# Toeplitz rows loaded from two DRAM copies of K, masked mean on TensorE, mixing matrix on ScalarE

**Trace summary.** One profiled execution on the slowest core, in us unless ns is written; L12 is line 12 of the kernel. 1 busy time (PEld: TensorE's weight loads), 2 busy tenths in 40 slices (PEclk: granted clock), 3 DMA queues, 4 the chain that ended last, 5 costly groups with the idle time before them and its releaser, 6 DMA issues.

```text
span 169.6 us, 2106 instructions
## 1 busy us (share of the span) xinstructions
PE 134.7 (79%) x699; PEld 108.8 (64%) x699; DVE 133.5 (79%) x244; ACT 63.6 (38%) x104; POOL 83.4 (49%) x91
## 2 busy tenths in 40 slices
PE   0287998419543999999966734999999999999991
PEld 0123117419533999999955734888888888888891
DVE  0599999999999999799999999999693334434441
ACT  0352216313471246276673644920611121111132
POOL 8077871999990099989997769920000000000000
PEclk9999999999965699999999995599999999999999
DMA  1599973029109346733730000000003221113333
GB/s 15 118 291 379 393 245 62 0 55 310 27 3 223 145 156 221 241 123 132 239 136 0 0 0 0 0 0 4 0 0 124 87 102 62 62 62 120 130 121 124
DMA packets 14587, 19.12 MB, mean 113 GB/s; under 512 B 5570, under 2 KB 5730, under 8 KB 14578
## 3 DMA queue, kind: packets, MB, share of 16 engines
q1 hardware_dynamic: 13006, 18.64, 33.1%
q10 hardware_dynamic: 1572, 0.36, 1.1%
HBM read 14.47 MB, written 4.54 MB: 112 GB/s over the span
## 4 chain that ended last, share of the span: by engine, by line
PE 54%; DVE 38%; issue 3%; DMA 3%; SPq 0%; DVEq 0%
PE psC L960 14%; PE psC L972 9%; PE psC L975 9%; PE psC L979 9%; DVE pm L497 3%; DVE xT L732 3%; DVE fU L497 3%; DVE nrm L725 3%; DVE quant L766 3%; DMA lns<-in_L_cond_scale_log_dram 3%; DVE quant L772 2%; DVE x_lo L787 2%; DVE quant L765 2%; DVE tU L678 2%; DVE w_in L780 2%
## 5 line engine op out<-in xcount | busy, mean ns | idle before, releaser
L960 PE MATMUL psC<-xT,toep 128*128 128x256 f32 (+3 forms) x256 | 41.6, 326 | 8.8 <-DVE xT L702 4.7
L960 PEld LDWEIGHTS psC<-xT,toep 128*128 128x128 f32 x256 | 39.2, 200 | 11.4 <-issue 5.2
L845 DVE SCALAR_TENSOR_TENSOR y_lo<-psC,gate,y_hi 128x512 fp32r<-128x512 f32 (+1 forms) x17 | 12.1, 718 | 23.6 <-ACT y_hi L478 23.6
L347 POOL TENSOR_TENSOR fU<-xT,mask 128x512 f32<-128x512 f32 x16 | 23.1, 1442 | 13.7 <-DVE xT L732 12.2
L972 PE MATMUL psC<-mt_hi,x_hi 128*128 128x512 f32 (+1 forms) x68 | 24.1, 397 | 0.0
L478 ACT ACTIVATE y_hi<-psC,gate 128x512 fp32r<-128x512 f32 (+1 forms) x17 | 11.0, 664 | 34.4 <-PE psC L979 34.1
L975 PE MATMUL psC<-mt_lo,x_hi 128*128 128x512 f32 (+1 forms) x68 | 23.6, 384 | 0.0
L354 POOL TENSOR_TENSOR tV<-fU 128x256 f32<-128x256 f32 x16 | 19.3, 1208 | 1.3
L453 ACT COPY toep<-hank 128x1024 f32<-128x1024 f32 x15 | 15.5, 1042 | 10.3 <-PE psC L960 10.3
L979 PE MATMUL psC<-mt_hi,x_lo 128*128 128x512 f32 (+1 forms) x68 | 17.2, 380 | 0.0
L972 PEld LDWEIGHTS psC<-mt_hi,x_hi 128*128 128x128 f32 x68 | 13.5, 201 | 2.7
(11 more groups left out here) (217 smaller groups left out, 236.5 us busy)
## 6 DMA issues: line engine op xcount, KB each, us to landing
hank<-kpad SPq DMA_DIRECT2D x16, 512.0 KB, 3.8
xrows<-in_x_dram SPq DMA_DIRECT2D x16, 256.0 KB, 8.3
out_dram<-osb SPq DMA_DIRECT2D x8, 256.0 KB, 2.4
out_dram<-quant SPq DMA_DIRECT2D x8, 256.0 KB, 2.4
w_in<-in_L_cond_weight_dram SPq DMA_DIRECT2D x1, 1024.0 KB, 8.3
wsel_dram<-wsel SPq DMA_DIRECT2D x1, 256.0 KB, 3.6
wrows<-wsel_dram SPq DMA_DIRECT2D x4, 64.0 KB, 2.4
lb<-in_L_cond_lora_B_dram ACTq DMA_DIRECT2D x1, 128.0 KB, 4.1
```

The lines of the kernel that those rows point to most:

```text
L347: g.tensor_tensor(mtmp.rearrange("p (n h b) -> p n h b", h=2, b=GB), pair, mask2[:, :, :].rearrange("p c (g b) -> p (c g) b", b=GB).unsque ...
L845: v.scalar_tensor_tensor(y_lo[:, g % 4, part], psC[(g + step) % NB][:, part], gate[:, g:g + 1], y_hi[:, g % 4, part].bitcast(F32), ALU.mul ...
L960: last = m.matmul(psC[i % 4][:, o:o + n], toep[:, i % NSLOT, j, d * P:(d + 1) * P], xh[:, 0:n // GB, :], start=(d == 0), stop=(d == NC - 1 ...
```

**Timings so far.**

| | value |
|---|---|
| median of 3 runs | 170.68 us (170.58 to 170.69) |
| span of the profiled execution | 169.6 us |
| TensorE busy | 134.7 us (79%) |
| VectorE busy | 133.5 us (79%) |
| ScalarE busy | 63.6 us (38%) |
| GpSimd busy | 83.4 us (49%) |
| chain of waits, by engine | PE 54%, DVE 38%, issue 3%, DMA 3% |

**Computes.**

```python
# L0: K[h, l] = 2 Re sum_n Ct[h, n] exp(dtA[h, n] l); causal convolution of every row with K (by FFT)
y = irfft(rfft(x, 2 * L) * rfft(K, 2 * L))[..., :L] + x * D[:, None]
x = x + y * (arange(L) < length_conv[:, None])[:, None, :]
# L1: masked mean of each row, 5-tap convolution over the channels, gate
m = einsum('bet,bt->be', x, arange(L) < length_gate[:, None]) / length_gate[:, None]
x = x + x * sigmoid(conv1d(m, conv_w))[:, :, None]
# L2: weight plus LoRA delta, scaled by groups of 128, searched in the codebook, straight through
normalized = (weight + delta) / scale
w = (cb[searchsorted(thresholds, normalized)] - normalized) + normalized
x = x + x @ (w * scale + delta).T
# L3: a 32 x 32 matrix for each batch, chosen by the condition
x = x + einsum('bct,bcd->bdt', x, weights[condition])
```

**Patch.** K is written to DRAM twice, unreversed and padded in front, and each channel of a pair is read back by a DMA directly into `toep`: 64 rows from each copy, with a row stride of -1 element. There are 6 buffers for pairs where there were 3, and ScalarE's reversing copy is gone. The masked mean is made by TensorE in 32 matmuls, with the gate's mask (`until`) as the stationary operand and `x_hi` and `x_lo` as the moving one; VectorE takes the diagonals, and the five taps, in 64 partitions, and a small matmul spreads the gates to the partitions. GpSimd's masking and folding and VectorE's adding of halves go. The mixing matrix's identity is added to the condition's weights at the start; its high and low parts are expanded by eight ScalarE activations. GpSimd adds the LoRA delta to the weight and normalizes it, after the kernel factors are done; before, it added earlier and VectorE normalized. Transposes and copies of x are also put in another order around the sines and the two halves of K.

```diff
-POOL_LOWER = (0,)
+POOL_LOWER = (13, 15)
+NSLOT = 6
+X_BEFORE_SIN, X_BEFORE_K, X_BETWEEN = 3, 5, 2
+X_ON_DVE = (7, 9, 11, 13, 15)
...
-        kpad = nc.dram_tensor("kpad", [H, PAD], F32, kind="Internal")
+        kpad = nc.dram_tensor("kpad", [2, H, PAD], F32, kind="Internal")
...
-            return bass.AP(kpad, 2 * i * PAD, [[1, P], [PAD, 2], [1, L]])
+        def toeplitz_rows(h):
+
+            return bass.AP(kpad, h * PAD + P, [[H * PAD - P // 2, 2], [-1, P // 2], [1, L]])
...
                 if i >= NSLOT:
-                    sp.wait_ge(S["turned"], i - NSLOT + 1)
-                sp.dma_start(hank[:, i % NSLOT, :, :], hankel_rows(i)).then_inc(in_hank[i % NSLOT], 16)
+                    sp.wait_ge(S["conv_done"], i - NSLOT + 1)
+                for j in range(2):
+                    sp.dma_start(toep[:, i % NSLOT, j, :], toeplitz_rows(2 * i + j)).then_inc(in_toep[i % NSLOT], 16)
...
             pool.wait_ge(S["delta_sb"], 4)
+            pool.wait_ge(S["kfac"], 2)
+            pool.wait_ge(S["scale_ready"], 1)
             for t in range(4):
                 g.tensor_tensor(w_in[:, t, :], w_in[:, t, :], dlt[:, t, :], ALU.add).then_inc(S["raw_ready"], 1)
...
+                g.tensor_tensor(nrm[:, t, :].rearrange("p (g k) -> p g k", k=P), w_in[:, t, :].rearrange("p (g k) -> p g k", k=P),
+                                inv_scale[:, 4 * t:4 * t + 4].unsqueeze(2).to_broadcast([P, 4, P]), ALU.mult).then_inc(S["nrm_ready"], 1)
...
-                g.tensor_tensor(mhalf[:, i % 4, :], mtmp[:, 0:half], mtmp[:, half:], ALU.add).then_inc(S["mhalf_ready"], 1)
...
-                    a.copy(toep[:, i % NSLOT, :, :], hank[:, i % NSLOT, :, ::-1]).then_inc(S["turned"], 1)
...
+            for part, whole in ((w_hi, g_hi), (w_lo, g_lo)):
+                for b in range(GB):
+                    last = a.activation(whole[:, :, b:P:GB], part[:, :, :].bitcast(F32), ACT.Copy, scale=own[:, b:b + 1])
...
-                v.tensor_tensor(dst, h2[:, 0], h2[:, 1], ALU.add).then_inc(S["mhalf_used"], 1)
...
+            def sums_out(k):
...
+                link(v.tensor_reduce(total[:, k * H // 4:(k + 1) * H // 4], diag[:, :, :], AX_X, ALU.add))
...
+            for k in range(1, TAPS):
+                last = v.scalar_tensor_tensor(taps[:, :], mean[:, k:k + H], cwt[0:B, k:k + 1], taps[:, :], ALU.mult, ALU.add)
...
+            def sums(k):
+                pe.wait_ge(S["masks"], 1)
+                pe.wait_ge(S["mt_lo_sb"], k + 1)
+                for part in (x_hi, x_lo):
+                    for c in range(NC):
+                        last = m.matmul(sum_banks[k][:, :], until[:, c, :, :].rearrange("p k b -> p (k b)"),
+                                        part[:, c, :, k * H // 4:(k + 1) * H // 4, :].rearrange("p g h b -> p g (h b)"),
+                                        start=(part is x_hi and c == 0), stop=(part is x_lo and c == NC - 1))
+                last.then_inc(S["sums"], 1)
+
+            pe.wait_ge(S["lo_ready"], NPAIR)
+            for k in range(4):
+                sums(k)
             for c in range(NC):
...
                 for g in range(NB):
                     upper_lower(g, c)
```

More of the change, by code:

```diff
@@ L78, in cond_resid_kernel @@
         cin = sb("cin", [P, N, 2])
-        drow = sb("drow", [1, H, RS])
+        drow = sb("drow", [1, H])
         dcol = sb("dcol", [1, H])
-        last_a = sb("last_a", [P, AS])
+        first_a = sb("first_a", [P, AS])
         cb = sb("cb", [P, NCODE])
@@ L142, in cond_resid_kernel @@
         keep = sb("keep", [P, NC, B], I32)
-        mask2 = sb("mask2", [P, NC, B])
+        until = sb("until", [P, NC, 2, B], F32R)
         linv = sb("linv", [P, B])
@@ L146, in cond_resid_kernel @@
         x_lo = sb("x_lo", [P, NC, NG, H, GB], F32R)
-        with nc.sbuf_tensor("toep", [P, NSLOT, 2, L], F32) as toep:
-            hank = spent("hank", [P, NSLOT, 2, L])
+        toep = spent("toep", [P, NSLOT, 2, L])
         y_hi = sb("y_hi", [P, 4, L], F32R)
@@ L151, in cond_resid_kernel @@
         osb = sb("osb", [P, 4, L])
[L152 to L159, removed]
+        diag = sb("diag", [B, H // 4, B])
+        total = sb("total", [B, H])
+        lown = sb("lown", [B, B])
+        linv_own = sb("linv_own", [B, 1])
+        mean = sb("mean", [B, H + TAPS - 1])
+        taps = sb("taps", [B, H])
+        gate_b = sb("gate_b", [B, H])
+        spread = sb("spread", [B, H, GB])
+        group = sb("group", [B, NG])
         out_slots = [osb[:, i, :] for i in range(4)] + [quant[:, i, :] for i in range(4)]
-        gsum = sb("gsum", [P, NG])
-        gmean = sb("gmean", [P, NG])
-        gth = sb("gth", [P, NG])
+        gth = sb("gth", [B, H])
         gate = sb("gate", [P, NG])
@@ L168, in cond_resid_kernel @@
         wrows = sb("wrows", [P, NG, H])
-        gmat = spent("gmat", [P, NG, P])
+        w_hi = sb("w_hi", [P, NG, H], F32R)
+        w_lo = sb("w_lo", [P, NG, H], F32R)
         g_lo = sb("g_lo", [P, NG, P], F32R)
@@ L174, in cond_resid_kernel @@
             "consts pool_chain par_chain thr_chain dve_chain dve_loop "
-            "drow_ready tV_ready pad_written k_written tanh_in tanh_done trig_in trig_done params params_T par_ready mags "
-            "sinV_in sinU_in sin_done kfac kfac_v k_done ksb_ready scale_ready raw_ready "
+            "drow_ready wall_ready tV_ready pad_written k_written tanh_in tanh_done trig_in trig_done params params_T par_ready mags "
+            "sinV_in sinU_in sin_done kfac kfac_v k_done ksb_ready scale_ready raw_ready nrm_ready "
             "lbT_done lbT_sb delta_done delta_sb sel_oh sel_done sel_sb sel_written sel_loaded "
-            "xt_done slot_ready slot_done turned_first turned conv_done conv_used mhalf_ready mhalf_used "
-            "weff wT_done mt_hi_sb mt_lo_sb ste_ready scaled masks own_ready slots_sb masked gmat_ready g_hi_ready g_lo_ready hi_ready lo_ready ymean gsum_ready gmean_ready chan gate_th gated y_hi_sb o_sb_act "
+            "xt_done slot_ready slot_done conv_done conv_used "
+            "weff wT_done mt_hi_sb mt_lo_sb ste_ready scaled masks own_ready slots_sb w_hi_sb w_lo_sb g_ready hi_ready lo_ready "
+            "sums sums_sb gate_in gate_th spread_ready spread_done gated y_hi_sb o_sb_act "
             "y_done y_sb o_done o_sb").split()}
@@ L183, in cond_resid_kernel @@
         in_x = [sem(f"in_x{i}") for i in range(NG)]
-        in_hank = [sem(f"in_hank{i}") for i in range(NSLOT)]
+        in_toep = [sem(f"in_toep{i}") for i in range(NSLOT)]
         stored = [sem(f"stored{i}") for i in range(8)]
@@ L191, in cond_resid_kernel @@
         wT_banks = (psX[0], psX[1], psA, psB)
-        mean_banks = (psX[0], psX[1], psA, psB)
+        sum_banks = (psX[0], psX[1], psA, psB)
         o_banks = (psX[0], psX[1], psA, psB)
@@ L225, in _ @@
             sp.wait_ge(S["consts"], 1)
-            sp.dma_start(kpad[:, L:PAD], zpad[:, :]).then_inc(S["pad_written"], 16)
+            for half in range(2):
+                sp.dma_start(kpad[half, :, 0:P], zpad[:, :]).then_inc(S["pad_written"], 16)
             sp.wait_ge(S["sel_sb"], 2)
@@ L233, in _ @@
                              ).then_inc(S["sel_loaded"], 16)
-            sp.wait_ge(S["pad_written"], 16)
+            sp.wait_ge(S["pad_written"], 32)
             for i in range(NPAIR):
                 if i % (NPAIR // 2) == 0:
-                    sp.wait_ge(k_written[i // (NPAIR // 2)], 16)
+                    sp.wait_ge(k_written[i // (NPAIR // 2)], 32)
                 if i >= NSLOT:
-                    sp.wait_ge(S["turned"], i - NSLOT + 1)
-                sp.dma_start(hank[:, i % NSLOT, :, :], hankel_rows(i)).then_inc(in_hank[i % NSLOT], 16)
+                    sp.wait_ge(S["conv_done"], i - NSLOT + 1)
+                for j in range(2):
+                    sp.dma_start(toep[:, i % NSLOT, j, :], toeplitz_rows(2 * i + j)).then_inc(in_toep[i % NSLOT], 16)
             for g in range(NG):
@@ L275, in _ @@
             g.tensor_scalar(phase_rad[:, :], pcol[:, :], float(N), 0.25 * TWO_PI, ALU.is_lt, ALU.mult)
-            g.tensor_scalar(last_a[:, :], ramp[:, 0:AS], float(AS - 1), None, ALU.is_equal).then_inc(S["consts"], 1)
-            link(g.memset(drow[:, :, :], 0.0))
+            g.tensor_scalar(first_a[:, :], ramp[:, 0:AS], 0.0, None, ALU.is_equal)
+            g.memset(mean[:, :], 0.0).then_inc(S["consts"], 1)
             pool.wait_ge(S["in_d"], 16)
-            g.tensor_scalar(drow[:, :, 0], dcol[:, :], 1.0, None, ALU.add).then_inc(S["drow_ready"], 1)
+            g.tensor_scalar(drow[:, :], dcol[:, :], 1.0, None, ALU.add).then_inc(S["drow_ready"], 1)
+            pool.wait_ge(S["in_wall"], 16)
+            g.tensor_scalar(wall[:, 0:H * H:H + 1], wall[:, 0:H * H:H + 1], 1.0, None, ALU.add).then_inc(S["wall_ready"], 1)
             pool.wait_ge(S["in_cond"], 16)
@@ L284, in _ @@
             g.tensor_scalar(onehot[:, :], condf[:, :], pcol[0:NK, 0:1], None, ALU.is_equal).then_inc(S["sel_oh"], 1)
[L286 to L296, removed]
             g.memset(magV[:, :, 0:1], 1.0)
```

(219 more changed lines are left out.)

11 lines of the change are left out of this document (removed).

**Effect.** The kernel now needs 68.4% more time.

The changed kernel takes 287.73 us (median of 4 runs, 286.54 to 287.99) against 170.65 us (170.58 to 170.69): a ratio of 1.684, 95% interval 1.680 to 1.688. The profiled execution took 287.59 us, its span is 284.3 us.

A forecast was written before the change was run, and what follows sets the result against it. It took VectorE as the bound up to about 104 us, then TensorE, with TensorE's convolution the limit after the change: 170.7 - 17 + 5.5 = 159, or 157.5 us with shorter kernel factors before K; range 151.5 to 164 us.

The forecast's parts named there:

- the earlier start: Start of the convolution: some 6 us earlier, since VectorE no longer normalizes; thresholds with it, limited by GpSimd's normalizing, say 5 us.
- VectorE's shorter work: In the convolution: VectorE loses the halves, 6.0 us; straight-through adds fall 3.4 us, eight operations like them and threshold passes 5 us.
- 17 of some 18 us: Convolution: savings together about 18 us, of which TensorE's convolution, then itself the limit, lets perhaps 17 through.
- rows that can't feed the convolution: Strongest way to slower: direct row loads keep the convolution's end at 104 us or later; 176 us; chance of slower 0.08.
- 6.0, 3.4, 5 and 5 us: Convolution savings: halves gone, straight-through adds, the eight operations like them with threshold passes, and the earlier start with its thresholds.
- The net of everything but the loads: Whole kernel: 17 us off, 5.5 us added in the last stage, and shorter kernel factors before K, from 170.7 to 157.5 us.
- the straight-through adds: VectorE in the convolution: with GpSimd emptied from about 48 us on, these adds fall by 4 x 0.85 = 3.4 us.
- The eight adds and subtractions like them and the threshold passes: VectorE in the convolution: these operations fall by an estimated 5 us with GpSimd emptied.
- The last stage: After the convolution: 32 matmuls for sums cost 7.3 us, less some 1.8 us for transposes; net cost about 5.5 us.

**Why the prediction was wrong.**

**The main cause.** The change reads each channel's 128 rows as 2 blocks of 64, one from each copy of K, and the outermost dimension of such a load bounds how many of the 16 DMA engines carry it. In the changed kernel the loads ran at a DMA share of 0.13 and 50 GB/s, as much as two engines at 25 GB/s each; 32 loads of 256 KB take 168 us so, and the convolution's last pair started at 209.3 us. With 32 loads of the same size read as 16 blocks of 8 rows out of one copy and nothing else altered, the share rose to as much as 1.01 and the kernel took 162.5 us in place of 287.7 us; these are not the rows that the convolution needs, so this shows the time alone. With four blocks the loads ran at a share of 0.27 and 100 GB/s and the kernel took 204.6 us. The kernel before, with its forward rows in two blocks and nothing else of the change but the second copy of K, took 280.3 us.

The Trainium skill states this rule in "DMA: Bandwidth & Descriptors", section "Why a DMA increments its semaphore by 16 and not by 1": the number of engines is the largest k up to 16 that divides the slowest dimension other than 1 of both access patterns. The measured shares of 0.13 for 2 blocks, 0.27 for 4 and up to 1.01 for 16 agree with it. By that rule the diff's `[H * PAD - P // 2, 2]` in front could have been read as two engines, without any trace.

**The step that failed.** The prediction took the earlier start and VectorE's shorter work, 17 of some 18 us, through to the end of the convolution, with TensorE's convolution "then itself the limit". That took for granted that the row loads keep up, and its sum has no term for them. What limited the convolution was the wait for its rows: TensorE stood idle for 91.3 us in it, and the last pair's rows landed at 209.1 us. The failure was named, as rows that can't feed the convolution, but priced as if the convolution ended at its old 104 us, which gave 176 us and a chance of 0.08. Nothing read from the trace supported that time; two engines at a 16th each of the 393 GB/s that the profile of the kernel before shows at its peak would have given 171 us of loading from 36 us on, and with a last stage of 65.6 + 5.5 us an end near 278 us.

**What held, seen with the loads in 16 blocks.** This variant measured what the rest of the change does. Most terms were nearly right, though as listed (6.0, 3.4, 5 and 5 us) they make 19.4 us where the prediction counted about 18:

- The net of everything but the loads was put at 13 us, to 157.5 us. Measured: 8.3 us, to 162.5 us.
- VectorE waits for GpSimd less: the straight-through adds were to fall by 3.4 us, and fell from 1525 to 692 ns, 4 x 0.833 = 3.3 us. The eight adds and subtractions like them and the threshold passes were to fall by an estimated 5 us, and fell from 22.4 to 17.0 us, 5.4 us.
- The last stage was to grow by about 5.5 us. From the first transpose of the effective weight to the end of the span it took 65.6 us before (103.99 to 169.6) and 70.5 us in the variant (89.73 to 160.2): 4.9 us more. In the changed kernel it is 70.8 us (213.5 to 284.3).
- The last stage was to start 17 us earlier and started 14.3 us earlier (103.99 to 89.73). The convolution's start was the term that was too large: it was to come some 6 us earlier, and came 3.8 us earlier (53.51 to 49.74). GpSimd's adding and normalizing now stand beside VectorE's masks, which come ahead of VectorE's copies of x. The eight mask operations, 0.24 to 0.45 us each before and done within 1.7 us, now take up to 1.34 us each, and 7.1 us from the first to the last. That GpSimd is what holds them is read from the timelines and was not tested by a run: each of the six long ones ends within 0.1 us after a GpSimd operation that began just before it, and the two that began between GpSimd operations took 0.24 and 0.27 us.

The last stage starts in the timeline before (start, duration, engine, line, idle time before) with this:

```profile
103.99 1.97 PE L939 MATMUL psX<-ident,quant 128*128 128x128 f32 x8 [4.81 <-DVE quant L774]
```

The masks beside GpSimd in the variant with 16 blocks:

```profile
35.06 1.27 POOL L323 TENSOR_TENSOR w_in<-w_in,dlt 128x512 f32<-128x512 f32 x1
35.08 1.34 DVE L663 TENSOR_SCALAR until<-lenf,pcol 128x128 fp32r<-128x128 f32 x1
...
36.34 0.24 DVE L662 TENSOR_SCALAR keep<-lenf,pcol 128x64 int32<-128x64 f32 x1
36.41 1.07 POOL L325 TENSOR_TENSOR nrm<-w_in,inv_scale 128x512 f32<-128x512 f32 x1
...
36.50 1.06 DVE L663 TENSOR_SCALAR until<-lenf,pcol 128x128 fp32r<-128x128 f32 x1
```

**What to carry to other kernels.**

Read a DMA's access pattern for its outermost size before its bytes: with 2 or 4 there, these loads left 14 or 12 of the 16 engines' worth of time idle, and a transfer off the critical path becomes the path. In the profile a flat GB/s line at a flat low busy share, with the queue's issue at the head of the chain of waits, was the mark of it here. And when work is moved off an engine's critical stretch, look at what stands beside it in the new place.

**What the runs showed of the hardware.**

With few DMA engines at work, one carried 25 GB/s of these 2 KB rows, in both directions of stepping: 50 GB/s at a share of two engines, 100 GB/s at a share of four. With 16 blocks each busy engine carried less: 216 GB/s at a share of 0.77 are 17.5 GB/s an engine. The queue that issues the loads was held by them: with two engines the first two issues took 0.55 us each, and later ones 5.15 us in the chain of waits, so the queue itself is shown as the path and not the transfers behind it.

TensorE's granted clock was 0.59 and 0.67 in stretches of the starved convolution, a mix of its two levels of 2.4 and 1.2 GHz, where TensorE was busy for 9.9 and 8.8 of 20 us in bursts between waits; with 16 blocks it was 1.00 with TensorE busy throughout. While the rows were still to come the chain of waits shows no cost of it, but the last pair, whose rows had landed, took 4.45 us at a granted clock of 0.59, where the 16 pairs of the variant with 16 blocks took 38.7 us, 2.4 us each: some 2 us of the 287.7.

GpSimd slowed VectorE one instruction at a time. In the variant with 16 blocks VectorE's 14 low parts took 674 ns at the least, 678 in the median and 1794 at the most; one of 1.34 us and the longest lay beside the two GpSimd subtractions of 1.25 and 1.59 us. The other way round, a GpSimd normalizing step that began 0.07 us after a VectorE copy of 1.22 us took 2.04 us there, where the three before it took 1.04 to 1.07 us. The row of VectorE's low parts (durations min/median/max, first and last start):

```profile
L740 DVE TENSOR_TENSOR x_lo<-xT,x_hi x14: 674/678/1794, 72.2 to 94.9; 128x512 fp32r<-128x512 f32 x14
```

The Trainium skill's "SBUF — State Buffer", section "Who interferes with whom", says that the two engines share a pair of ports, and that the one which comes second there waits for the other's whole instruction. The trace of the kernel before agrees: the 64-element add that began at 43.54 us ended at 46.12 us, just after GpSimd's multiply, which ran from 42.44 to 46.04 us. No run here took GpSimd's work away by itself, so for the other operations this rests on the two traces side by side.
